# A decoder layer on one core: weighting in runs of two key tiles, sums merged by head, and another order of the projection pieces

## What was changed

Each probability tile gets a fourth buffer, and the weighting runs for two tiles at a time, at the odd tiles, one to two tiles later than before. Transposes stand at tiles 0, 2 and 4 (bank 0), the values at 1, 3 and 5 (bank 1), the keys at 6, 8 and 10. The query broadcast moves from tile 3 to tile 2, the flag's load from tile 8 to tile 6. The bound product of a batch moves from tile 8 of step b-2 to tile 0 of step b-1, just behind the transposes, and judging it too. VectorE merges the sums of both heads before the denominator product, so that one product remains of two; the value bias is folded once into the output bias before the loop.

```diff
-        SOME_AT = 3
-        FLAG_AT = 8
+        SOME_AT = 2
+        FLAG_AT = 6
+        TURNED, VALUED, KEYED = {0: 0, 2: 1, 4: 2}, {1: 0, 3: 1, 5: 2}, {6: 0, 8: 1, 10: 2}
...
-                        at_least(act, pv_done, KT * b + t - 2)
+                        at_least(act, pv_done, KT * b + t - 3)
...
+                elif t in VALUED and s.has(1):
+                    j = VALUED[t]
+
+                    if j == 0:
+                        at_least(pe, klo_ev, NJ * (b + 2))
+                        at_least(pe, v_ev, NJ * (b + 1))
+                    else:
+                        pe.wait_ge(v_ev, NJ * (b + 1) + j)
+                    for n in range(TPB):
+                        k0 = (TPB * j + n) * KP
+                        last = nc.tensor.matmul(psA[0:KP, 1, n * D:(n + 1) * D], ctxT[:, s.par(1), k0:k0 + KP],
+                                                wvT[:, :], start=True, stop=True)
+                    last.then_inc(vp_done, 1)
...
+            def weigh_two(s, k, t):
+
+                weigh(s, k, t)
+                weigh(s, k, t + 1)
...
-                for h in range(2):
-                    last = nc.tensor.matmul(psM[:, 0:GQ].rearrange("p (a q) -> p a q", a=2), sel_den[:, h, :],
-                                            raw[:, :, h, :], start=(h == 0), stop=(h == 1))
-                last.then_inc(den_done, 1)
+                nc.tensor.matmul(psM[:, 0:GQ], sel_den[:, 0, :], own[:, :, :].rearrange("p a q -> p (a q)"),
+                                 start=True, stop=True).then_inc(den_done, 1)
...
+            def bound(s):
+
+                pe.wait_ge(qk_ready, s.b + 2)
+                if s.has(0):
+                    pe.wait_ge(nmax_ready, s.b + 1)
+                if s in steps[3:5]:
+                    pe.wait_ge(tern_ev, steps.index(s) - 1)
+                nc.tensor.matmul(psM[0:1, 0:H], qk_max[:, :], head_cols[:, :], start=True,
+                                 stop=True).then_inc(bound_done, 1)
...
                     piece(s, t)
+                    if t == 0 and s.has(1):
+                        bound(s)
+                    if t == FLAG_AT and s.has(1):
+
+                        pe.wait_ge(calm_ready, b + 2)
+                        pe.reg_load(pe_calm, calm[0:1, bass.ds(b + 1, 1)])
                     if t == KT - 1 and s.has(1):
                         maxima(s)
-                    if t == 0 and s.has(-1):
-                        weigh(s, -1, KT - 1)
-                    elif t > 0 and s.has(0):
-                        weigh(s, 0, t - 1)
                     if t == 1 and s.has(-1):
+                        weigh_two(s, -1, KT - 2)
+                    elif t > 1 and t % 2 and s.has(0):
+                        weigh_two(s, 0, t - 3)
+                    if t == 4 and s.has(-1):
                         denominators(s)
...
                 dve.wait_ge(pv_done, KT * s.b)
-                nc.vector.tensor_copy(raw[:, :, :, :].rearrange("p a h q -> p (a h q)"), psV[:, 0:2 * GQ]
-                                      ).then_inc(raw_ready, 1)
+                parts = psV[:, 0:2 * GQ].rearrange("p (a h q) -> p a h q", a=2, h=2)
+                nc.vector.tensor_scalar(even[:, :, :], parts[:, :, 0, :], head_of[:, 0:1], None, ALU.mult
+                                        ).then_inc(rec_c, 1)
+                dve.wait_ge(rec_c, 2 * s.b - 1)
+                nc.vector.scalar_tensor_tensor(own[:, :, :], parts[:, :, 1, :], head_of[:, 1:2], even[:, :, :],
+                                               ALU.mult, ALU.add).then_inc(raw_ready, 1)
...
-                for a in range(2):
-                    last = nc.vector.scalar_tensor_tensor(oT[:, a, s.par(-1) * S:(s.par(-1) + 1) * S], o_0[:, a, :],
-                                                          bv_c[:, a:a + 1], o_1[:, a, :], ALU.add, ALU.add)
-                last.then_inc(o_ready, 1)
+                nc.vector.tensor_tensor(oT[:, :, s.par(-1) * S:(s.par(-1) + 1) * S], own[:, :, :], rec[:, :, :],
+                                        ALU.mult).then_inc(o_ready, 1)
...
-                    if t == 0 and s.has(-1):
-                        sums(s)
                     if t == 0 and s.has(1) and s is not steps[1]:
                         mask_of(s)
+                    if t == 0 and s.has(1):
+                        judged(s)
                     if t == 1 and s.has(-1):
-                        divided(s)
...
+                        sums(s)
+                    if t == SOME_AT + 1 and s.has(1):
+                        queries(s)
```

More of the change, by code:

```diff
@@ L446, in _ @@
             for a, bias in enumerate((bout_r, bo_r)):
+                if a == 1:
+                    pool.wait_ge(bo_ready, 1)
                 for q in range(NQ):
@@ L528, in step @@
                 for t in range(KT):
-                    if s is FIRST and t == 5:
+                    if s is FIRST and t == 4:
                         std(4, NP // 2, NP)
@@ L541, in step @@
                         act.wait_ge(sc_done, KT * b + t + 1)
-                        at_least(act, pv_done, KT * b + t - 2)
+                        at_least(act, pv_done, KT * b + t - 3)
                         nc.scalar.activation(
-                            probs[:, t % 3, :].rearrange("p (h n) -> p h n", h=2),
+                            probs[:, t % 4, :].rearrange("p (h n) -> p h n", h=2),
                             psS[0:KP, 2 * (t % 2):2 * (t % 2) + 2, 0:G * GQ // 2], ACT.Exp).then_inc(exp_done, 1)
-                    if s.has(2) and t < NJ:
-                        j = t
+                    if s.has(2) and t in TURNED:
+                        j = TURNED[t]
                         act.wait_ge(tr_done, NJ * (b + 2) + j + 1)
                         at_least(act, vp_done, NJ * (b + 1))
-                        nc.scalar.copy(ctxT[:, s.u, j * JW:(j + 1) * JW], psA[:, j % 2, 0:JW]).then_inc(ctxT_ev, 1)
-                    elif s.has(2) and t < 2 * NJ:
-                        j = t - NJ
+                        nc.scalar.copy(ctxT[:, s.u, j * JW:(j + 1) * JW], psA[:, 0, 0:JW]).then_inc(ctxT_ev, 1)
+                    elif s.has(2) and t in KEYED:
+                        j = KEYED[t]
                         act.wait_ge(kp_done, NJ * (b + 2) + j + 1)
@@ L632, in _ @@
                         pe.wait_ge(x2_ready, NQ + 2 * u + 1)
+                    if half == 1 and u == 0:
+                        pe.wait_ge(bv_ready, 1)
+                        for a in range(2):
+                            last = nc.tensor.matmul(bank1[0][3][0:TOK, 2 * D:3 * D], bv_w[:, a, :], woT[:, a, :],
+                                                    start=(a == 0), stop=(a == 1))
+                        last.then_inc(bv_done, 1)
                     for k in range(QUAD):
@@ L655, in _ @@
                     last.then_inc(o1_done, 1)
+                if half == 1:
+                    pe.wait_ge(bo_ready, 1)
                 for u in range(2):
@@ L686, in piece @@
                 b = s.b
-                j = t % NJ
-                if t < NJ and s.has(2):
+                if t in TURNED and s.has(2):
+                    j = TURNED[t]
                     if j == 0:
@@ L692, in piece @@
                         at_least(pe, klo_ev, NJ * (b + 2))
-                        at_least(pe, v_ev, NJ * (b + 1))
-                    if j == 2:
-                        pe.wait_ge(ctxT_ev, NJ * (b + 2) + 1)
+                    else:
+                        pe.wait_ge(ctxT_ev, NJ * (b + 2) + j)
                     for n in range(TPB):
-                        last = nc.tensor.transpose(psA[:, j % 2, n * KP:(n + 1) * KP], cin[:, s.u, TPB * j + n, :],
+                        last = nc.tensor.transpose(psA[:, 0, n * KP:(n + 1) * KP], cin[:, s.u, TPB * j + n, :],
@@ L698, in piece @@
                                                    ident[0:KP, 0:KP])
                     last.then_inc(tr_done, 1)
-                elif NJ <= t < 2 * NJ and s.has(2):
-                    pe.wait_ge(ctxT_ev, NJ * (b + 2) + min(j + 2, NJ))
+                elif t in VALUED and s.has(1):
[3 more added lines that the diff above has]
+                        at_least(pe, v_ev, NJ * (b + 1))
+                    else:
+                        pe.wait_ge(v_ev, NJ * (b + 1) + j)
[4 more added lines that the diff above has]
+                    last.then_inc(vp_done, 1)
+                elif t in KEYED and s.has(2):
+                    j = KEYED[t]
+                    if j == 0:
+                        pe.wait_ge(ctxT_ev, NJ * (b + 3))
+                    if j == 1:
+                        at_least(pe, v_ev, NJ * (b + 2))
@@ L703, in piece @@
                     if j == 2:
                         pe.wait_ge(klo_ev, NJ * (b + 2) + 1)
-                    nc.tensor.matmul(psA[:, (j + 1) % 2, 0:JW], wkT[:, :], ctxT[:, s.u, j * JW:(j + 1) * JW],
+                    nc.tensor.matmul(psA[:, j % 2, 0:JW], wkT[:, :], ctxT[:, s.u, j * JW:(j + 1) * JW],
```

(64 more changed lines are left out.)

43 lines of the change are left out of this document (16 added, 27 removed).

## The computation

```python
Q = proj(query, Wq, bq); K = proj(key, Wk, bk); V = proj(value, Wv, bv)   # key = value = ctx, 16 heads of 8
scores = jnp.einsum('bhqd,bhkd->bhqk', Q, K) / np.sqrt(D_K)
scores = jnp.where(m == 0, NEG, scores)
attn = jax.nn.softmax(scores, axis=-1)
x = jnp.einsum('bhqk,bhkd->bhqd', attn, V)
x = x.transpose(0, 2, 1, 3).reshape(b, -1, D_MODEL)
return x @ Wo.T + bo
```

## The kernel as it stood

| what | value |
|---|---|
| median of 3 runs | 823.98 us (816.89 to 830.91) |
| profiled execution | 821.39 us, span 819.4 us |
| granted TensorE clock, mean | 0.977 |
| busy TensorE / VectorE / ScalarE / GpSimd | 91% / 68% / 64% / 27% |
| chain that ended last | TensorE 85%, VectorE 5%, issue 4%, ScalarE 4% |
| key high half on ScalarE (L558), mean of one | 677 ns |
| reciprocal of the denominators (L1165), mean of one | 858 ns |
| one exponential (L543), 12 per batch | 918 ns |

### One profiled run, no edit

The page is one execution under the profiler, slowest core; times in us unless marked ns, Lnnn a source line. Parts: engine busy times, 40 slices in busy tenths (PEclk is TensorE's granted clock), DMA queues, the critical chain, the costliest instruction groups (busy, mean ns, idle before and its releaser), DMA issues.

```text
span 819.4 us, 28710 instructions
## 1 busy us (share of the span) xinstructions
PE 749.4 (91%) x11338; PEld 542.3 (66%) x11339; DVE 560.8 (68%) x1265; ACT 527.7 (64%) x734; POOL 217.5 (27%) x278
## 2 busy tenths in 40 slices
PE   4886799999999999999999999999999999998967
PEld 2653577677676767676777777676767677776547
DVE  6686877766676767777777767676767676775463
ACT  1344466666676666666666766676766666666777
POOL 4114322222333333333333333333333222231000
PEclk9788899999999999999999999999999999999999
DMA  7106876758677777676777777777777777550001
GB/s 156 32 0 146 194 184 161 175 151 183 167 176 167 177 166 173 163 180 155 179 172 173 170 159 169 174 178 176 174 178 178 178 177 177 142 129 14 1 12 34
DMA packets 106725, 119.81 MB, mean 146 GB/s; under 512 B 31264, under 2 KB 84288, under 8 KB 106688
## 3 DMA queue, kind: packets, MB, share of 16 engines
q1 hardware_dynamic: 106688, 119.29, 62.7%
HBM read 90.11 MB, written 29.16 MB: 146 GB/s over the span
## 4 chain that ended last, share of the span: by engine, by line
PE 85%; DVE 5%; issue 4%; ACT 4%; POOL 1%; DMA 1%; SPq 0%; DVEq 0%; ACTq 0%; POOLq 0%
PE psV L733 24%; PE psS L805 23%; PE psA L719 11%; PE psA L705 10%; PE psA L697 5%; PE psM L748 2%; ACT hT L579 1%; PE psM L827 1%; PE psM L759 1%; PE psS L871 1%; PE psS L897 1%; DMA bo_r<-in_L_xattn_bo_dram 1%; DVE stat L1312 1%; DVE m L1196 0%; PE psS L653 0%
## 5 line engine op out<-in xcount | busy, mean ns | idle before, releaser
L543 ACT ACTIVATE probs<-psS 125x896 f32<-125x896 f32 x384 | 352.3, 918 | 219.7 <-PE psS L805 211.0
L464 POOL COPY stack<-mb 57x750 int32<-57x750 int32 x256 | 200.9, 837 | 464.6 <-DVE mb L1208 464.6
L805 PE MATMUL psS<-qs,stack 121*128 121x112 bf16 x3072 | 219.0, 215 | 24.4 <-issue 23.9
L733 PE MATMUL psV<-probs,vt 125*32 125x112 f32 x6144 | 227.9, 266 | 4.1 <-ACT probs L543 3.9
L805 PEld LDWEIGHTS psS<-qs,stack 121*128 121x128 bf16 x3072 | 163.3, 98 | 77.6 <-issue 74.0
L733 PEld LDWEIGHTS psV<-probs,vt 125*32 125x32 f32 x6144 | 134.8, 109 | 109.1 <-issue 79.2
L1159 DVE COPY raw<-psV 128x224 f32<-128x224 f32 x32 | 12.5, 392 | 159.6 <-PE psV L733 159.6
L719 PE MATMUL psA<-wvT,ctxT 128*125 128x128 f32 x768 | 106.3, 282 | 2.1 <-DVE khl L1251 1.6
L705 PE MATMUL psA<-ctxT,wkT 128*128 128x500 f32 x192 | 102.1, 614 | 1.5 <-DVE khl L1251 1.1
L719 PEld LDWEIGHTS psA<-wvT,ctxT 128*125 128x125 f32 x768 | 92.2, 189 | 3.3 <-DVE khl L1251 2.6
L1251 DVE SCALAR_TENSOR_TENSOR khl<-psA,bk_c,khl 128x500 bf16<-128x500 f32 x96 | 69.9, 728 | 6.5 <-ACT khl L558 6.4
(11 more groups left out here) (194 smaller groups left out, 574.4 us busy)
## 6 DMA issues: line engine op xcount, KB each, us to landing
stack<-khl_scratch SPq DMA_DIRECT2D x64, 750.0 KB, 9.1
khl_scratch<-khl SPq DMA_DIRECT2D x32, 750.0 KB, 3.6
cin<-in_ctx_dram SPq DMA_DIRECT2D x32, 672.0 KB
mask_in<-in_mask_BxSxS_ik_dram SPq DMA_DIRECT2D x32, 281.2 KB
qhl_scratch<-qhl SPq DMA_DIRECT2D x32, 112.0 KB, 1.8
qs<-qhl_scratch SPq DMA_DIRECT2D x64, 56.0 KB, 1.9
cin<-in_ctx_dram SPq DMA_DIRECT2D x32, 78.0 KB
mask_in<-in_mask_BxSxS_ik_dram SPq DMA_DIRECT2D x32, 46.9 KB
```

Source lines behind the costliest of these rows:

```text
L464: nc.gpsimd.tensor_copy(stack[CROW:ROWS, s.par(1), g * S2:(g + 1) * S2].bitcast(I32), mb[CROW:ROWS, :].bitcast(I32)).then_inc(rep_done, 1)
L543: nc.scalar.activation(probs[:, t % 3, :].rearrange("p (h n) -> p h n", h=2), psS[0:KP, 2 * (t % 2):2 * (t % 2) + 2, 0:G * GQ // 2], ACT.E ...
L733: last = nc.tensor.matmul(psV[32 * j:32 * j + 32, a * GQ:(a + 1) * GQ], vt[:, s.par(k), t, g, :], probs[:, t % 3, g * GQ:(g + 1) * GQ], st ...
L805: last = nc.tensor.matmul(psS[:, 2 * (t % 2) + g // 4, (g % 4) * GQ:(g % 4 + 1) * GQ], keys_of(s.u, g, t), qs[0:ROWS, s.u, g, :], start=Tr ...
```

## Measured

Slower: a run takes 0.66% more time than it did.

The kernel after the change takes 827.44 us (median of 15 runs, 821.99 to 833.66), the one before 823.98 us in the runs beside it (816.61 to 831.49). The ratio is 1.0066 with a 95% interval of 1.0034 to 1.0098: a small loss, clear of the noise, where a gain of 20 us was forecast.

The account below looks back on a forecast made before the run. TensorE was taken to bound the loop. Savings of 1.3 us per batch less 0.7 us for waits on VectorE left 0.6 us, over 32 batches 20 us: 824 becomes 804 us, between 777 and 826.

Parts of the forecast that it names:

- That TensorE sets the loop before: Loop over the batches: TensorE bounds it, one batch costing about 20.8 us, so what it loses between groups counts.
- the pair of weightings: TensorE, six weightings per batch that now follow another weighting: 0.1 us saved each, 0.6 per batch, the least certain term.
- the flag's gap: TensorE, flag's register load now behind a key product of 0.90 us: most of the gap goes, about 0.4 us per batch.
- half a denominator product: TensorE, per batch: half of a denominator product that takes 0.63 us is removed, saving about 0.27 us.
- The wait on VectorE: TensorE's second value product waits on VectorE's first copy of the values: 0.7 us charged per batch.
- the row of work: VectorE, from last key product to first value copy: some 7.4 us, while TensorE reaches that point after 6.7.
- The bound product, which it put into the same 0.7: TensorE, tile 0: the bound product waits in the same VectorE chain, with no charge beyond the 0.7 us per batch.
- VectorE's lighter finish of a batch: VectorE, end of a batch: its lighter work lies off the path, so no gain was counted.
- The way to no gain: Loop: pairs give nothing, load costs as much, VectorE stalls TensorE 1.0 us per batch at tiles 0 to 3; 847 us.

## Review

### Why the prediction was wrong

It forecast 804 us (777 to 826), a gain of 20 us; the change gave 827.4 against 824.0 us, a ratio of 1.0066.

**Main cause.** The new places of the transposes, keys, values and of the steps tied to them turn a large gain into a small loss. With everything else of the change in (weighting in pairs, merged sums, one denominator product, folded bias) and these places left as they were, the kernel takes 761.1 us, 0.930 of before; with them 827.4, 1.0066 of before. The traces of these two are 65 us apart. Of this 9.3 us lie ahead of the first score (3.7 of them in the self-attention, where runs of the same code differ by as much), and about 1.84 us per batch (41.86 against 38.18 us for two) make up the rest. In the steady stretch from 300 to 640 us, TensorE's idle time accounts for 1.5 of the 1.84: 1.60 us per batch with the new places, 0.10 without. The other 0.34 is in groups that count as busy, and no run takes them apart. Which of the moved pieces costs how much was tested only for VectorE's mask pass, for GpSimd's copies and for the first preparing step; the single bank of transposes and values was not tried by itself.

**That TensorE sets the loop before, and that groups and gaps on it are what counts:** right. Its chain share was 85%, and what took work off it without new waits came through: with the weighting in pairs as the only change, the kernel took 779.7 us.

**The savings: the pair of weightings, put at 0.1 us, the flag's gap, put at 0.4 per batch, and half a denominator product, put at 0.27:** all too small. A pair saves 0.13 us behind it (0.91 for 32 products, twice 0.52 before) and about 0.1 in front of it, some 1.3 us per batch where 0.6 was set. The flag's gap, 0.6 us on average, went whole. And it was put down to the wrong part: the pairs alone remove it with the load still at tile 8. The denominator products took 0.54 us per batch before and take 0.21 after. Pairs and denominator together are 1.6 us; in the changed kernel 1.06 of it shows as less busy time per batch (20.39 to 19.33 between 300 and 640 us), where 0.87 was forecast. What takes the rest is open.

**The wait on VectorE, 0.7 us per batch: this is the term that failed in the loop.** The mechanism was right, and so, nearly, was the row of work: from the end of the last key product (421.24, the start of the group behind it) to the end of the first copy of the values (428.94) it took 7.7 us, where 7.4 were forecast. Taking 1.5 us out of it, by reading fewer columns of the mask, brought the kernel to 804.6 us. But the sum charged one wait at the second value product, and there are more. The bound product, which it put into the same 0.7, waits up to 0.70 us by itself, as it stands right behind the last keys and needs their maxima: 8.7 us in 19 batches. The query broadcast waits in every second batch, 3.7 us. And the third value product waits as well, 0.40 us, on a copy that stands behind the queries, and those had become slow: 785, 761 and 876 ns in place of 318, 277 and 393. They had been moved into the 6.3 us in which GpSimd copies the mask. Letting GpSimd wait for them brought them to 249, 277 and 393 ns, and the kernel to 811.7 us. So the idle time of TensorE was 1.59 us per batch, not 0.7, against 0.79 before, and the loop gained 0.24 us per batch, not 0.6.

The Trainium skill, "SBUF — State Buffer", section "Who interferes with whom", says that VectorE and GpSimd share one pair of SBUF ports as an exclusive lock, which an instruction with two SBUF inputs or in a two-port mode needs. These rows agree: steps that read SBUF alone grew by up to 2.7 times, while the value copy, which reads PSUM, stayed at 683 ns in both kernels.

**Nothing was charged ahead of the loop: the step that was left out.** The first score comes at 99.5 us in place of 89.8. Per batch the sum held terms; for the two preparing steps it held none, although they have no scores or weightings to hide a delay behind. With the transposes in one bank and the keys at tiles 6 to 10, the keys of the first batch leave 13.3 us after the first transposes in place of 7.3. Their load is then still running when the queries are stored, and that store lands 11.4 us after its issue. So the first score comes 34.0 us after the first transposes in place of 28.6: 5.4 us of the 9.7. With the first preparing step put back alone it was 28.4 us again, and with all the places put back too. The other 4.2 us lie in the self-attention ahead of it. The longer constants and the bias product are not shown to cost them: with both in, and these places left as they were, the transposes began at 61.7 us, 0.5 later than before, and in the kernel with GpSimd's extra wait at 61.7 too. That phase differs by up to 3.8 us between runs of the same code up to there, and why stays open. In the loop the first four batches lost another 3.8 us, of which 2.1 fall on the fourth; it has a gap of 2.10 us on TensorE that no releaser explains, where the same batch before has one of 1.22.

**That VectorE's lighter finish of a batch lies off the path:** for the new places no wait in the list stands behind it, but no run tests it; for the old ones it is wrong. There, merged sums and one denominator product took the kernel from 779.7 to 761.1 us, more than the product's own 0.2 to 0.3 us per batch can give.

**The way to no gain that the prediction named** was a stall of 1.0 us per batch with no gain from pairs or flag, at 847 us. Half of it happened: the stall was larger, and the gains came as well.

### What to carry to other kernels

When a saving on the bounding engine comes bundled with a new order of its pieces, price the order by itself: for every buffer that is down to one bank, write out the whole row of work of the engine that frees it, through every product that waits on it, not only to the first. Count a wait at each of these products, not one for the row. Then ask which instructions land beside GpSimd's copies, and what the order does to the steps ahead of the loop, where no other work hides a delay. Here the saving was worth 7% and the order cost 8% of the time.

### What the runs showed of the hardware that was not expected

- A small store beside a large load is slow whichever queue issues it. The 112 KB of queries land in 1.8 us before the change, where they are issued 12.6 us behind the load of 2 x 750 KB, in 8.4 us when issued 5.9 us behind it, and in 8.1 us from ScalarE's queue. The Trainium skill, "DMA: Bandwidth & Descriptors", section "Issuing engines are not separate DMA queues", says that transfers of all issuing engines run on the same 16 DMA engines and interleave; the run agrees, and 872.3 us is what it cost to have ScalarE wait for them.
- In the steady loop, a register load cost TensorE nothing where a value product of 1.1 us stood ahead of it, with only the small bound product between, and 0.49 to 0.68 us where a weighting of 16 short products stood between them. With the pairs alone the load stayed at its tile and the gap was gone.
- A weighting costs TensorE time on both sides. 16 of its products take 0.52 us up to the next group and 32 take 0.91; and the group in front of them takes about 0.1 us longer to the next start than in front of scores or a piece.
- One more wait made the kernel faster, a pair of batches from 41.86 to 40.64 us and the whole from 827.4 to 811.7, as it kept GpSimd off VectorE's steps.
- In some steps outside the steady loop TensorE stood for 1.2 to 2.1 us behind the flag's new place at tile 6, with no releaser in the trace (at 113, 182, 709 and 732 us). Such gaps are not new with that place: the kernel before has one of 1.22 us (at 160), and the one with the pairs alone one of 2.4. No run was made on it, and the cause stays open.
